# Loads and stores of a whole eight (2 MB) in place of a quad (1 MB) in a conditioned residual kernel

## The diff under test

The ring keeps its bytes and is viewed as two quads of 8 KB per partition. A load of eights 1 to 15 and every store are one transfer of 2 MB in place of two of 1 MB. The first eight is still loaded as two quads with the weights W1 and W2 between them; its first quad has a semaphore of its own, and TensorE waits for both. The semaphore counts per slot fall from 32 to 16. A store is issued once both engines have written their halves.

```diff
-    x_quads = x.rearrange("(g t) (q r) h -> g (t q) r h", t=T, r=2)
-    out_quads = out.rearrange("(g t) (q r) h -> g (t q) (r h)", t=T, r=2)
+    x_eights = x.rearrange("(n j t) (q r) h -> n (t q) j (r h)", j=2, t=T, r=2)
+    out_eights = out.rearrange("(n j t) (q r) h -> n (t q) j (r h)", j=2, t=T, r=2)
...
-        ring = sb("ring", [P, SLOTS, 2, 2, H])
+        ring = sb("ring", [P, SLOTS, 2, 2 * H])
...
-                    sp.wait_ge(stored[before % SLOTS], 32 * (before // SLOTS + 1))
-                for j in range(2):
-                    sp.dma_start(ring[:, n % SLOTS, j, :, :], x_quads[2 * n + j]).then_inc(x_in[n % SLOTS], 16)
-                    if n == 0 and j == 0:
-                        sp.dma_start(w1_sb[:], w1).then_inc(w1_in, 16)
-                        sp.dma_start(w2_sb[:], w2).then_inc(w2_in, 16)
+                    sp.wait_ge(stored[before % SLOTS], 16 * (before // SLOTS + 1))
+                if n == 0:
+
+                    sp.dma_start(ring[:, 0, 0, :], x_eights[0, :, 0, :]).then_inc(first_quad_in, 16)
+                    sp.dma_start(w1_sb[:], w1).then_inc(w1_in, 16)
+                    sp.dma_start(w2_sb[:], w2).then_inc(w2_in, 16)
+                    sp.dma_start(ring[:, 0, 1, :], x_eights[0, :, 1, :]).then_inc(x_in[0], 16)
+                else:
+                    sp.dma_start(ring[:, n % SLOTS, :, :], x_eights[n]).then_inc(x_in[n % SLOTS], 16)
...
                 act.wait_ge(straight_added, 2 * n + 2)
-                act.dma_start(out_quads[2 * n], ring[:, out_slot(n), 0, :, :].rearrange("p r h -> p (r h)")
-                              ).then_inc(stored[n % SLOTS], 16)
                 act.wait_ge(crossed_added, 2 * n + 2)
-                act.dma_start(out_quads[2 * n + 1], ring[:, out_slot(n), 1, :, :].rearrange("p r h -> p (r h)")
-                              ).then_inc(stored[n % SLOTS], 16)
+                act.dma_start(out_eights[n], ring[:, out_slot(n), :, :]).then_inc(stored[n % SLOTS], 16)
             for n in range(EIGHTS - SLOTS, EIGHTS):
-                act.wait_ge(stored[n % SLOTS], 32 * (n // SLOTS + 1))
+                act.wait_ge(stored[n % SLOTS], 16 * (n // SLOTS + 1))
...
-                pe.wait_ge(x_in[n % SLOTS], 32 * (n // SLOTS + 1))
+                if n == 0:
+                    pe.wait_ge(first_quad_in, 16)
+                pe.wait_ge(x_in[n % SLOTS], 16 * (n // SLOTS + 1))
```

More of the change, by code:

```diff
@@ L87, in cond_resid_kernel @@
         x_in = [sem(f"x_in{k}") for k in range(SLOTS)]
+        first_quad_in = sem("first_quad_in")
         stored = [sem(f"stored{k}") for k in range(SLOTS)]
@@ L183, in _ @@
                         here, there = slice(half * C, (half + 1) * C), slice((1 - half) * C, (2 - half) * C)
-                        last = nc.scalar.activation(ring[there, out_slot(n), 1, ro, :], out_rows(ro, 1)[here, :],
+                        last = nc.scalar.activation(ring[there, out_slot(n), 1, ro * H:(ro + 1) * H], out_rows(ro, 1)[here, :],
                                                     ACT.Identity, bias=bias_mixed[here, ro, 1, n:n + 1])
@@ L257, in _ @@
                     dve.wait_ge(multiplied, 2 * n + ro + 1)
-                    nc.vector.tensor_scalar(ring[:, out_slot(n), 0, ro, :], out_rows(ro, 0),
+                    nc.vector.tensor_scalar(ring[:, out_slot(n), 0, ro * H:(ro + 1) * H], out_rows(ro, 0),
                                             bias_mixed[:, ro, 0, n:n + 1], None, ALU.add).then_inc(straight_added, 1)
@@ L330, in _ @@
                                         blocks[rows, 2 * n + j, ri, ro, :, :].rearrange("p u q -> p (u q)"),
-                                        ring[rows, n % SLOTS, j, ri, b * BANK:(b + 1) * BANK],
+                                        ring[rows, n % SLOTS, j, ri * H + b * BANK:ri * H + (b + 1) * BANK],
                                         start=ri == 0, stop=ri == 1)
```

## The computation

```python
h = gelu(embedding @ W0 + b0); h = gelu(h @ W1 + b1)
att = softmax(h @ W2 + b2, axis=-1)                     # 128 x 8
agg_w = einsum('bk,koi->boi', att, weight[..., 0])      # 128 x 64 x 64
agg_b = att @ bias_k
out = x + einsum('boi,bih->boh', agg_w, x) + agg_b[:, :, None]
```

## Where the time went without the edit

| | before |
|---|---|
| time, median of 3 runs | 167.06 us |
| the profiled execution's own time | 167.12 us |
| its span | 165.3 us |
| TensorE matmul busy | 126.6 us (77%) |
| ScalarE busy | 78.6 us (48%) |
| VectorE busy | 50.4 us (30%) |
| moved by DMA | 67.62 MB, mean 409 GB/s |
| a load, from issue to landing | 15.3 us (median of 32) |
| a store, from issue to landing | 25.4 us (median of 32) |

### Its profile

The page is one execution under the profiler, slowest core; times in us unless marked ns, Lnnn a source line. Parts: engine busy times, 40 slices in busy tenths (PEclk is TensorE's granted clock), DMA queues, the critical chain, the costliest instruction groups (busy, mean ns, idle before and its releaser), DMA issues.

```text
span 165.3 us, 2879 instructions
## 1 busy us (share of the span) xinstructions
PE 126.6 (77%) x1298; PEld 51.0 (31%) x1298; DVE 50.4 (30%) x55; ACT 78.6 (48%) x74; POOL 1.6 (1%) x9
## 2 busy tenths in 40 slices
PE   0568434999999999999999999999995999800000
PEld 0347322333333333333333333333331444200000
DVE  2015830034433343333433334333443033410000
ACT  0350054057765577656776567765645555730000
POOL 1001000000000000000000000000000000000000
PEclk9999999999999999999999999999999599995555
DMA  5999999999999999999999999999999999999993
GB/s 175 388 390 416 422 420 414 424 422 416 428 424 428 418 430 424 426 422 430 418 424 426 428 424 424 430 418 432 420 428 422 430 422 426 422 430 426 426 426 135
DMA packets 9969, 67.62 MB, mean 409 GB/s; under 512 B 1252, under 2 KB 1766, under 8 KB 1766
## 3 DMA queue, kind: packets, MB, share of 16 engines
q1 hardware_dynamic: 4896, 33.63, 49.2%
q10 hardware_dynamic: 5062, 33.82, 48.8%
HBM read 33.89 MB, written 33.55 MB: 408 GB/s over the span
## 4 chain that ended last, share of the span: by engine, by line
PE 70%; issue 11%; ACT 4%; ACTq 2%; POOL 1%; POOLq 0%
PE psum L328 65%; ACT ring L184 4%; PE psum L300 3%; ACTq L191 2%; PE psum L287 1%; POOL bias_wide L145 0%; POOLq L36 0%; POOL identity L138 0%; POOL identity L136 0%; POOLq L138 0%; POOLq L347 0%
## 5 line engine op out<-in xcount | busy, mean ns | idle before, releaser
L328 PE MATMUL psum<-ring,blocks 64*64 64x512 f32 x1024 | 114.9, 609 | 6.3 <-issue 4.3
L184 ACT ACTIVATE ring<-psum,bias_mixed 64x1024 f32<-64x1024 f32 x64 | 71.0, 1109 | 48.3 <-PE psum L328 43.7
L328 PEld LDWEIGHTS psum<-ring,blocks 64*64 64x64 f32 x1024 | 42.4, 137 | 78.4 <-issue 78.4
L258 DVE TENSOR_SCALAR ring<-psum,bias_mixed 128x1024 f32<-128x1024 f32 x32 | 41.1, 1284 | 82.0 <-PE psum L328 82.0
L173 ACT ACTIVATE blocks<-psum,sample_mask 128x1024 f32<-128x1024 f32 x4 | 4.1, 1115 | 11.2 <-PE psum L300 11.2
L300 PE MATMUL psum<-att_blocks,wturned 32*32 32x128 f32 x256 | 5.6, 414 | 2.7 <-issue 2.7
L300 PEld LDWEIGHTS psum<-att_blocks,wturned 32*32 32x32 f32 x256 | 4.4, 135 | 3.7 <-issue 3.2
L249 DVE SCALAR_TENSOR_TENSOR blocks<-psum,sample_mask,sample_eyes 128x1024 f32<-128x1024 f32 x4 | 4.9, 1276 | 1.2 <-PE psum L300 1.2
L265 PE MATMUL psum<-identity,cond_sb 128*128 128x128 f32 x1 | 0.5, 476 | 6.2 <-DMA cond_sb<-in_cond_dram 6.2
L161 ACT ACT_TABLE_LOAD x1 | 1.3, 1283 | 4.2 <-issue 4.2
L265 PEld LDWEIGHTS psum<-identity,cond_sb 128*128 128x128 f32 x1 | 0.2, 183 | 6.2 <-DMA cond_sb<-in_cond_dram 6.2
(11 more groups left out here) (30 smaller groups left out, 10.9 us busy)
## 6 DMA issues: line engine op xcount, KB each, us to landing
ring<-in_x_dram SPq DMA_DIRECT2D x32, 1024.0 KB, 15.3
out_dram<-ring ACTq DMA_DIRECT2D x32, 1024.0 KB, 25.4
wsets<-in_L_cond_weight_dram ACTq DMA_DIRECT2D x1, 128.0 KB, 9.1
cond_sb<-in_cond_dram ACTq DMA_DIRECT2D x1, 64.0 KB, 5.4
w_sb<-in_L_cond_W_dram SPq DMA_DIRECT2D x1, 64.0 KB
w_sb<-in_L_cond_W_dram ACTq DMA_DIRECT2D x1, 64.0 KB
b_sb<-in_L_cond_b_dram ACTq DMA_DIRECT2D x2, 0.5 KB
w_sb<-in_L_cond_W_dram SPq DMA_DIRECT2D x1, 4.0 KB
```

The costliest lines, as they stand in the source:

```text
L184: last = nc.scalar.activation(ring[there, out_slot(n), 1, ro, :], out_rows(ro, 1)[here, :], ACT.Identity, bias=bias_mixed[here, ro, 1, n:n ...
L258: nc.vector.tensor_scalar(ring[:, out_slot(n), 0, ro, :], out_rows(ro, 0), bias_mixed[:, ro, 0, n:n + 1], None, ALU.add).then_inc(straight ...
L328: last = nc.tensor.matmul(out_rows(ro, j)[half * C:(half + 1) * C, b * BANK:(b + 1) * BANK], blocks[rows, 2 * n + j, ri, ro, :, :].rearran ...
```

## On the chip

The edit hardly moved the run time (-0.16%).

The kernel after takes 166.82 us (median of 20 executions), the kernel before 167.18 us beside it; the ratio is 0.9984, with a 95% interval of 0.9977 to 0.9991. That is 0.27 us less by the ratio (0.36 us by the medians), and 0.15 to 0.38 us by its interval. A second set of runs gave 0.9995 (0.9984 to 1.0005). So the first set shows a small gain, and the second alone would not, as its interval holds 1; the two intervals share 0.9984 to 0.9991, which is 0.15 to 0.27 us.

A forecast was written before the change was run, and what follows sets the result against it. The prediction took DMA transfers to bound the kernel; 31 closing packets fewer per engine, all on the path, save 0.9 us (0.4 to 1.7), the later stores nothing, giving 166.2 us, range 165.0 to 167.4.

The forecast's parts named there:

- the DMA engines bound the kernel: Where the change acts, transfers bound: engines busy from 5 to 160 us, 425 GB/s in the middle; TensorE no rival.
- the pieces stay 8 KB and 31 small packets per engine go: On the DMA queues: data still cut into 8 KB packets, 4096 per queue; 31 transfers go, one small packet per engine each.
- The price of a closing packet: On each DMA engine: 13 to 55 ns for each of 31 packets, 0.4 to 1.7 us in all, taken as 0.9 us.
- low bound: 13 ns per packet, from 0.6 us lost in the early 5 us at 374 instead of 425 GB/s; 0.4 us in all.
- The upper bound of 55 ns: The most allowed for one closing packet on a DMA engine; 31 of them make 1.7 us.
- the later store of the first half of each 2 MB costs nothing: At the stores: first half of each eight stored about 1 us later, off the path behind a 17 us backlog.
- The way to the slower side: In the transfers: packets alternating 1 MB apart, or uneven finish, cost half a per cent of rate, 167.9 us; slower 0.15.

## Afterwards

### Why the prediction was right in its direction and wrong in its size

The main cause of the measured outcome: with loads and stores of 2 MB each DMA engine handles 31 closing packets fewer (4 B, one for each transfer taken away), and such a packet takes only 9 ns in the trace's records. 31 x 9 ns = 0.28 us; measured were 0.27 us (0.15 to 0.38). In the middle stretch, where the engines stayed full in all seven traces, taken with transfers of 256 KB to 2 MB, moving 40 MB took 6.3 ns longer for each closing packet from the fewest to the most, which makes 0.20 us of the 31. A second set of runs gave a ratio of 0.9995 (0.9984 to 1.0005) where the first gave 0.9984 (0.9977 to 0.9991): the 0.20 us, a ratio of 0.9988, lie in both intervals, the 0.28 us in the first alone.

- **That the DMA engines bound the kernel: right.** Their share is 1.01 in the middle before and after, and while TensorE's last matmuls end 4.6 us earlier after the change, the span moved by 0.33 us only.
- **That the pieces stay 8 KB and 31 small packets per engine go: right.** 496 packets went, all under 512 B, and the 8203 of 8 KB or more stayed. (The pieces that lie 1 MB apart belong to the two quads, of 1 MB each, that a 2 MB transfer joins; the prediction calls them the halves of a quad.)
- **The price of a closing packet, put between 13 and 55 ns and taken as some 29 ns (0.9 us in all): wrong, and the step that failed.** It is 9 ns by the records and 6 ns in the slope, so the term was three times too large, and even its low bound was too high. That bound charged the slow stretch from 5 to 10 us (374 GB/s) to the small packets in it, as if a closing packet cost as much as the others. By the records they are mostly pieces of the weights: 275 packets of 512 B at 27 ns and 116 of 1 KB at 46 ns (medians), beside 107 closing packets at 9 ns. Nor does the stretch follow the number of closing packets: it reads between 374 and 390 GB/s in kernels that load the same weights there, and the 390 is of two kernels that close more transfers, not fewer. The upper bound of 55 ns came from no row. The trace had the price: its records of single packets.
- **That the later store of the first half of each 2 MB costs nothing: right.** With the order of the new kernel but transfers of 1 MB the kernel took 167.01 us against 167.07 us before.
- **The way to the slower side, pieces that alternate between places 1 MB apart or a more uneven finish: did not come.** The kernel just named alternates in the same way and lost nothing that can be seen, and the last 1 MB took 4.02 us after the change and 4.07 us before.

The direction stands on the count; the size of a gain so near the scatter does not repeat well. The measured 166.82 us lies inside the range of 165.0 to 167.4, but that range held no change as well; the ratio of 0.9984 is a change of less than 0.2%, to which the prediction gave a chance of 0.23, against 0.62 for a faster kernel.

The Trainium skill, page "DMA: Bandwidth & Descriptors", section "Anatomy of one DMA — SWDGE (gpsimd) path", says of transfers issued from GpSimd that on trn2 the write of the semaphore is a "tiny" bubble, essentially free beside the receipt of the data. The trace, whose transfers are issued from SyncE and ScalarE, agrees in kind: the packet of 4 B that closes a transfer takes 9 ns in a queue where one of 8 KB takes 309. By the same page's "Rules for kernel authors", maximum bandwidth takes 128 partitions and at least 1 MiB per transfer; here 512 KB over 64 partitions for loads and stores cost 0.6%, and 2 MB in place of 1 MB gave back 0.16% and 0.05% in the two sets of runs.

### What to carry to other kernels

Where the DMA engines are full and the packets stay as large, merging two transfers saves only the packet that closes one on each engine; count those and multiply by their recorded duration (9 ns here) before expecting more. From 1 MB up that was a tenth or two of a per cent at most here. The transfers below 1 MB that were tried, all over every second or fourth partition, cost more than their packets: look at the last microsecond, where one engine may finish alone, and at the issuing engine's queue. Take the price of a small thing from its own records, not from a stretch that holds it among other work.

### What the runs showed of the hardware that had not been expected

- Finer transfers made the end uneven. With loads of 256 KB, and with 512 KB for both, the last 1 MB took 5.07 and 5.02 us against 4.07, and the last closing packet came 1.0 and 1.2 us behind the one before it (0.2 us in the kernel before), as if one engine finished alone. Transfers of 1 MB over even and odd partitions did not do this (3.91 us). Which engine lags and why it does so only with more than the 64 transfers of x and out that the kernel before makes is open; the records don't name the engine, and nothing was run on it.
- A store that takes every second or fourth partition is dearer to issue. The issues of the stores on ScalarE's queue (ns, shortest/median/longest), in order: the kernel before, the kernel after, the order of the kernel after in 1 MB by even and odd partitions, 256 KB over every fourth partition for loads and stores, and the loads alone in 256 KB:

```profile
L188 ACTq DMA_DIRECT2D out_dram<-ring x16: 333/338/850, 38.3 to 145.2; - x16
...
L193 ACTq DMA_DIRECT2D out_dram<-ring x16: 374/378/425, 38.6 to 141.6; - x16
...
L196 ACTq DMA_DIRECT2D out_dram<-ring x32: 607/636/3387, 38.8 to 145.3; - x32
...
L194 ACTq DMA_DIRECT2D out_dram<-ring x64: 476/617/922, 37.9 to 163.4; - x64
...
L196 ACTq DMA_DIRECT2D out_dram<-ring x16: 338/338/384, 38.6 to 154.7; - x16
```

  A store of 1 MB took 0.34 us over all partitions and 0.64 us over every second one, so the size is not what makes the 256 KB dear at 0.62 us. Eight of these for each 2 MB of output, on the queue of an engine that also computes, made ScalarE late and let the DMA engines run dry; that run lost 2.7%, of which 186 packets at 6 ns are 0.7%.
- An issue on ScalarE's queue can stand, and hold up the computing behind it. The chain of waits of the kernel before (start us, us, what), around an issue on ScalarE's queue:

```profile
119.40 1.11 ACT ring L184
120.50 0.01 issue
120.52 1.12 ACT ring L184
121.64 0.02 issue
121.66 4.09 ACTq L191
125.74 0.05 issue
125.79 1.11 ACT ring L184
...
128.17 15.70 PE psum L328 x128
```

The same chain in the kernel after:

```profile
27.16 112.07 PE psum L331 x1024
```

One issue of a 1 MB store stood for 4.09 us, the bias additions came behind it and TensorE behind them; with 16 stores of 2 MB the longest issue took 0.43 us, and TensorE ran through all 1024 matmuls. The number of stores does not explain it: with the loads alone in 256 KB the same 32 stores of 1 MB took at most 0.38 us to issue. What an issue waits for is open. It was worth nothing here, behind a backlog of some 17 us; in a kernel bound by compute it may count, which was not run.
